# The weights of five samples: one reduction over the innermost dimension, or three additions in place

**Trace summary.** One profiled execution on the slowest core, in us unless ns is written; L12 is line 12 of the kernel. 1 busy time (PEld: TensorE's weight loads), 2 busy tenths in 40 slices (PEclk: granted clock), 3 DMA queues, 4 the chain that ended last, 5 costly groups with the idle time before them and its releaser, 6 DMA issues.

```text
span 677.4 us, 11254 instructions
## 1 busy us (share of the span) xinstructions
PE 502.2 (74%) x3970; PEld 389.7 (58%) x3970; DVE 512.1 (76%) x913; ACT 316.2 (47%) x627; POOL 389.5 (58%) x264
## 2 busy tenths in 40 slices
PE   5769999999999520994141148675778999999996
PEld 3437888767787420794021136564565677777774
DVE  3798999888999470595446799999757477887776
ACT  3605556665777250563043966642135344444431
POOL 3795776776999045067012568686306375666653
PEclk9888999999999555698565555565558899999999
DMA  9906000000000201601725101111000000000001
GB/s 332 312 1 182 1 0 1 1 0 1 0 1 15 111 22 56 192 17 35 262 61 31 37 22 34 33 34 37 20 3 0 0 1 0 1 0 1 1 0 32
DMA packets 48538, 32.09 MB, mean 47 GB/s; under 512 B 23928, under 2 KB 40013, under 8 KB 48094
## 3 DMA queue, kind: packets, MB, share of 16 engines
q1 hardware_dynamic: 47054, 28.76, 14.7%
q0 software_dynamic: 1280, 1.83, 0.8%
q10 hardware_dynamic: 144, 0.72, 0.3%
HBM read 25.55 MB, written 6.41 MB: 47 GB/s over the span
## 4 chain that ended last, share of the span: by engine, by line
PE 50%; DVE 28%; issue 8%; POOL 4%; ACT 4%; DMA 4%; SPq 0%; POOLq 0%; DVEq 0%; ACTq 0%
PE ps L1546 13%; PE ps L1547 12%; PE ps L1548 12%; DVE att L1313 5%; DVE ps L1325 4%; DVE mx L962 4%; PE ps L1575 2%; POOL chosen_rows L543 2%; POOL steps L627 1%; PE ps L1529 1%; DVE hh L1161 1%; DVE ps L1331 1%; PE ps L1728 1%; PE ps L1685 1%; ACT hat L803 1%
## 5 line engine op out<-in xcount | busy, mean ns | idle before, releaser
L599 POOL TENSOR_TENSOR pTl<-pT,pTh 128x512 fp32r<-128x512 f32 (+1 forms) x102 | 130.7, 1295 | 38.4 <-ACT pTh L715 23.3
L530 POOL TENSOR_TENSOR hl<-hraw,hh 128x512 fp32r<-128x512 f32 x48 | 67.9, 1415 | 62.6 <-DVE hh L1161 62.6
L714 ACT ACTIVATE pT<-ps 128x512 f32<-128x512 f32 (+1 forms) x102 | 61.3, 601 | 59.2 <-DVE ps L1022 56.1
L897 ACT ACTIVATE sg<-ps,late 128x512 f32<-128x512 f32 x64 | 43.9, 688 | 75.2 <-PE ps L1548 75.2
L1513 DVE SCALAR_TENSOR_TENSOR hraw<-ps,late,sg 128x512 f32<-128x512 f32 x64 | 47.8, 746 | 38.0 <-ACT sg L897 38.0
L627 POOL TENSOR_TENSOR steps<-hat,aseg 128x2080 f32<-128x2080 f32 x15 | 69.0, 4606 | 6.3 <-DVE att L1313 5.7
L1034 DVE TENSOR_TENSOR ps<-ps,pT 128x512 f32<-128x512 f32 x100 | 69.0, 690 | 0.4
L962 DVE TENSOR_REDUCE mx<-ps 128x1 f32<-128x512 f32 (+2 forms) x64 | 60.6, 971 | 10.8 <-PE ps L1575 10.7
L506 POOL TENSOR_TENSOR wsplit<-w,wsplit 128x512 fp32r<-128x512 f32 x24 | 31.8, 1341 | 54.5 <-ACT wsplit L727 29.9
L715 ACT ACTIVATE pTh<-ps 128x512 fp32r<-128x512 f32 (+1 forms) x102 | 61.1, 599 | 0.0
L1022 DVE TENSOR_TENSOR ps<-ps,nmB 128x512 f32<-128x512 f32 x76 | 52.8, 695 | 9.7 <-PE ps L1548 6.4
(11 more groups left out here) (256 smaller groups left out, 1288.3 us busy)
## 6 DMA issues: line engine op xcount, KB each, us to landing
w<-in_w SPq DMA_DIRECT2D x3, 2048.0 KB, 8.4
vwin<-window_values SPq DMA_DIRECT2D x128, 26.0 KB
ctxT<-in_ctxT SPq DMA_DIRECT2D x3, 1024.0 KB, 9.8
chosen_rows<-blank SPq DMA_DIRECT2D x1, 1440.0 KB, 6.6
xg<-chosen_rows SPq DMA_DIRECT2D x8, 144.0 KB, 2.2
expert_rows<-blank SPq DMA_DIRECT2D x1, 1024.0 KB, 9.5
late<-in_late SPq DMA_DIRECT2D x1, 957.0 KB, 11.1
early<-in_early ACTq DMA_DIRECT2D x1, 705.5 KB, 6.1
```

Source lines behind the costliest of these rows:

```text
L530: pool.tensor_tensor(hl[:, n % 2, c, :], hraw[:, c, :], hh[:, n % 2, c, :].bitcast(F32), ALU.subtract).then_inc(s_hlp, 1)
L599: pool.tensor_tensor(pTl[0:n, j % NPB, :], pT[0:n, j % NPB, :], pTh[0:n, j % NPB, :].bitcast(F32), ALU.subtract).then_inc(s_pl, 1)
L714: act.activation(pT[0:n, j % NPB, :], ps[0:n, j % 3, :], ACT.Exp).then_inc(s_p, 1)
```

**Timings so far.**

- median of three runs: 677.33 us
- profiled execution: 679.41 us, span 677.4 us
- PE busy: 502.2 us (74%)
- DVE (VectorE) busy: 512.1 us (76%), 913 instructions
- ACT (ScalarE) busy: 316.2 us (47%)
- POOL (GpSimd) busy: 389.5 us (58%)
- DVE att L1313, share of the chain that ended last: 5%
- DVE ps L1325, share of that chain: 4%
- POOL steps L627, share of that chain: 1%

**Computes.**

```
B, M, D, H, NK = (4, 256, 128, 16, 5)
...
xg = loc_x / (key_len - 1) * 2.0 - 1.0
ix = ((xg + 1.0) * key_len - 1.0) / 2.0
x0 = jnp.floor(ix)
dx = ix - x0
...
sk = 0.5 * (w0 * _gather_pad0(Kh, i0) + w1 * _gather_pad0(Kh, i1))
sv = 0.5 * (w0 * _gather_pad0(Vh, i0) + w1 * _gather_pad0(Vh, i1))
scores = jnp.einsum('bhqd,bhqkd->bhqk', Qh / math.sqrt(HD), sk)
attn = jax.nn.softmax(scores, axis=-1)
ctx = jnp.einsum('bhqk,bhqkd->bhqd', attn, sv)
```

**Patch.** The sum over five samples is made by three additions instead of one reduction. The first adds samples 2 and 3 to samples 0 and 1, in place in `hatw`; the second adds sample 1 to sample 0; the third adds sample 4 and writes `att`. Each of the first two is followed by a wait for its own end (`nlink`). The waits ahead of the sum, the signal behind it and the buffers stay as they were.

```
-                    dve.tensor_reduce(att[:, k % 2, :, 0:FOLDED].rearrange("p b n -> p n b"), hatw[:, k % 2, :].rearrange("p (n b k) -> p n b k", b=BB, k=NK),
-                                      X, ALU.add).then_inc(s_at, 1)
+                    w = hatw[:, k % 2, :].rearrange("p (n b k) -> p n b k", b=BB, k=NK)
+                    nlink(dve.tensor_tensor(w[:, :, :, 0:2], w[:, :, :, 0:2], w[:, :, :, 2:4], ALU.add))
+                    nlink(dve.tensor_tensor(w[:, :, :, 0], w[:, :, :, 0], w[:, :, :, 1], ALU.add))
+                    dve.tensor_tensor(att[:, k % 2, :, 0:FOLDED].rearrange("p b n -> p n b"), w[:, :, :, 0], w[:, :, :, 4],
+                                      ALU.add).then_inc(s_at, 1)
```

**After the run.** Run time went up by 3.4%.

The changed kernel takes 699.47 us (median of 4 runs, 698.27 to 700.76) where the kernel before takes 676.56 us beside it: a ratio of 1.0345, 95% interval 1.0302 to 1.0387, or 22.9 us slower.

The account below looks back on a forecast made before the run. VectorE was taken to bound the stage around the change; waits for GpSimd of 4 x 2.7 + 2 x 0.5 + 3 = 15 us, with additions nearly neutral by elements, led to 692 us, range 682 to 711 in 8 of 10 cases.

Parts of the forecast that it names:

- VectorE bounds the stage: Around the change, VectorE hardly idles between 388 and 490 us, so whatever a sum takes longer moves the end.
- The sums wait for GpSimd: Each addition reads two SBUF tensors and would wait for GpSimd's product under way, as L1350 seemed to (5.46 us).
- the waits of a pair of batches: In the pair shown, the first sum waits 2.1 us and the second 0.6 us: 2.7 us a pair.
- whole term for waiting: All waits for GpSimd in the stage: 4 x 2.7 + 2 x 0.5 + 3 = 15 us.
- the six pairs: Pairs of batches: about four wait 2.7 us each; two, with other VectorE work before the sum, about 0.5 us.
- the first and last sums: Sums at the stage's start and end, put at 3 us of waiting together.
- By elements alone nearly neutral: Three linked additions of 832, 416 and 416 numbers take about 2.2 us, against the reduction's 2.31 us.
- lower figure of 0.84 ns an element: Low end of the estimated VectorE cost, 0.84 to 1.1 ns an element plus a fixed 0.15 us.
- reads at a stride of five: The additions' reads at a stride of five numbers could cost more; no size given.
- The way to end not slower: L1350 is slow through its broadcast operands, not GpSimd; additions run undisturbed in 2.2 us: 676 us; no separate chance.

**Why the direction and the wait were right, and a cost of nearly the same size was missed.**

**The main cause.** The kernel became 22.9 us slower for two reasons. Each addition reads two tensors from SBUF, and so stands still until a product that GpSimd has begun is done. And the additions read and write scattered numbers (every fifth one of `hatw`, and every 64th place of `att`), which makes the three of one sum 0.7 us longer than the reduction even undisturbed. With GpSimd's products cut from 2,080 numbers to 40, the additions took 684.92 us instead of 699.47: 14.6 us are waiting. The kernel with the reduction, given the same cut, took 674.14 us: what the additions cost almost without waiting is 10.8 us. (Some 1.7 us of waits stayed in the cut; 16 times 0.7 us are 11 us, and the 95% interval of the second of these times, taken against the kernel before, is 2.9 us wide.) The cut gave the reduction's kernel itself 2.9 us (677.0 to 674.14 us), since VectorE's own product no longer waited there. 14.6 and 10.8 less 2.9 make 22.5 us; these steps lead from one kernel to the other and so add up by construction, and the other 0.4 us lie between two medians of the kernel before. That no third cost is left, another run shows: with contiguous reads and writes and the cut, the additions took 673.82 us, as the reduction did.

**VectorE bounds the stage: right.** It was busy for 97% of the stage before and after; in the profiles the stage grew by 24.5 us and VectorE's busy time in it by 23.4 us.

**The sums wait for GpSimd: the mechanism was right, and the size came near, in part by luck.** The prediction read it from one operation, VectorE's own product of `hat` and `aseg`, which took 5.46 us and ended 2.19 us after GpSimd's end. After the change the same operation found GpSimd idle and took 2.33 us. With operations that read one tensor from SBUF in place of the additions, at the same strides and in place too, the longest first one took 1.12 us beside GpSimd's whole products, where the addition took up to 3.13 us. So it is the second operand in SBUF that meets GpSimd, and not the writing in place. A product of VectorE with one operand in PSUM and one in SBUF took 707 ns in all 16 places, beside GpSimd's products too. The prediction put the waits of a pair of batches at 2.1 and 0.6 us. In the pair of the profile after, the first additions took 3.10 and 1.61 us against 1.10 undisturbed: 2.0 and 0.5 us. Its whole term for waiting was 15 us, and the cut of GpSimd's products took away 14.6 us, or 11.7 us net of the wait that VectorE's own product no longer has. The parts were less exact than the sum. By the lengths of the single additions, the six pairs waited 10.7 us, where the prediction had 11.8; the first and last sums waited 5.9 us, where it put 3 us without a working; and it did not take off the 3.1 us by which VectorE's own product got shorter. That the last two nearly cancel is luck.

The section "Who interferes with whom" of the page "SBUF — State Buffer" in the Trainium skill says that a VectorE instruction with two SBUF inputs contends with a GpSimd instruction that reads SBUF, that the pair of ports they share is an exclusive lock, and that the order of issue decides which of the two blocks. This trace agrees both ways: where VectorE's first addition began 0.16 us ahead, GpSimd's product of 320 numbers took 1.67 us instead of 0.86, and between two linked additions GpSimd got in with its long product, so that a third addition of 0.91 us took 5.17 us. The same section of the Trainium skill says that a `tensor_reduce` never contends on this chip. The trace agrees: the reduction took 2.31 or 2.32 us in all 16 places, with GpSimd's products whole or cut.

**By elements alone nearly neutral, 2.2 us for three linked additions: wrong.** This is the step that failed. It took the length of an addition from its count of elements, by a predicated copy and a reduction. Undisturbed, the additions took 1.10, 0.90 and 0.91 us, 2.9 us and with the links 3.0 us, against 2.31 us for the reduction: 0.7 us a sum, some 11 us in 16 sums, and the 10.8 us above are the price that the runs show. Of contiguous numbers the additions took 1.02, 0.59 and 0.59 us, just the 2.2 us of the estimate. (Its lower figure of 0.84 ns an element does not follow from the copy and the reduction, which give 1.03 ns and a fixed 0.16 us; its 2.2 us does.) So the count was right and the placement was the price: with single numbers at a distance, 416 of them cost 0.31 us more. The prediction named reads at a stride of five as something that could cost more, and gave them no term. The forecast of 692 us lies 7.5 us under the result: the 10.8 us are missing, less the 2.9 us that VectorE's own product gave back and that it did not count, and less 0.4 us by which its waits were too long. The range, 682 to 711 us, held the result.

The section "Memory Cachelines" of the page "Advanced Engine Details and Errata" in the Trainium skill says that at least two hits on a line of 16 bytes of SBUF are needed to absorb the latency of an access, and that a different line for each access has a penalty. The trace agrees: the first addition, which takes numbers two by two at a distance of 20 bytes, took 1.10 us against 1.02 contiguous, and the others, which take single numbers, 0.90 against 0.59.

**The way to end not slower: fell.** It held that VectorE's own product is slow through its broadcast operands. It took 2.33 us with the same operands as soon as GpSimd was idle.

**What stays open.** Each of a scattered read and a scattered write is enough to make an addition of 416 numbers long (0.90 us with only the read scattered, 0.86 us with only the write), and both together hardly more than one (0.91 us); why they don't add up was not tried.

**What to carry to other kernels.**

Before an operation of VectorE with one SBUF tensor is replaced by ones with two, look in the timeline at what GpSimd does at that place: an addition of 1.1 us took 3.1 us here, while the reduction and operations with one SBUF operand beside the same GpSimd work kept their length. Before an elementwise operation is counted by its elements, look at whether its numbers lie next to each other: here 416 of them took 0.59 us so, and 0.90 us as single numbers at a distance. The reduction over the innermost dimension read its numbers in order, and wrote only one for five. And a single operation that is oddly long in the trace before (5.46 us for 2,080 numbers) is worth following to its cause, since it can price a whole change.

**What was not expected of the hardware.**

A scattered read and a scattered write cost about the same and do not add: 0.90 and 0.86 us alone and 0.91 us together, where the contiguous addition took 0.59 us.

The reduction wrote into `att` at the same scattered places in 2.31 us for 2,080 numbers read, about as long as VectorE's own product of 2,080 numbers, which writes them in order (2.33 us undisturbed): its 416 scattered writes, one for five reads, showed no price.
